# The nine-way maximum of a neighbourhood search: one reduction in place of a tree of eight maxima

### What does this kernel compute?

```python
center = jnp.einsum('nchw,oc->nohw', feature, w_center)
step = jax.nn.relu(jnp.einsum('nchw,oc->nohw', feature, w_step))
prob = jax.nn.sigmoid(jnp.einsum('nchw,oc->nohw', feature, w_prob))
offset = jnp.transpose(center * step, (0, 2, 3, 1))
th = jnp.minimum(jnp.round(gh[None] + offset[..., 0]), h - 1)
tw = jnp.minimum(jnp.round(gw[None] + offset[..., 1]), w - 1)
tgt = jnp.mod((th * w + tw).reshape(n, h * w).astype(jnp.int32), h * w)
sample = jax.vmap(lambda idx: grid_flat.at[idx].set(grid_flat))(tgt).reshape(n, h, w, 2)
...
sampled = _grid_sample_bilinear(feature, ngrid)
proped = sampled * prob + feature * (1.0 - prob)
return feature * prob + proped * (1.0 - prob)
```

### What was edited?

For a group of the main size the nine planes now lie side by side: the ninth (`spare`) is moved to the end of the first buffer of `obuf`, just ahead of the eight planes in the second. One `tensor_reduce` over a view with the nine planes innermost (a stride of 400 elements) takes the maximum, and writes it to `win`, whose windows have been read by then. `keep` reads it from there. The tail group keeps its tree. The instruction that makes `e[6]` in `keep` is now issued for the tail group only, where alone it is used. The number of steps that a group adds to its semaphore goes from 7 to 4, for the tail group it is 8.

```diff
-NEAR_STEPS = 7
+NEAR_STEPS = 4
+NEAR_TAIL_STEPS = 8
...
-        spare = near_at[:, taken + 2 * step_n:taken + 3 * step_n]
+        spare = near_at[:, ROWS * W - step_n:ROWS * W]
+        assert taken + 2 * step_n <= ROWS * W - step_n
+        nine = obuf[:, :, :].rearrange("q k n -> q (k n)")[:, ROWS * W - step_n:ROWS * W + 8 * step_n].rearrange(
+            "q (k i) -> q i k", k=SIDE * SIDE)
...
                 def begin(group, steps):
 
-                    nr.n = (group + (GROUPS + 1) * p) * NEAR_STEPS + steps
+                    nr.n = group * NEAR_STEPS + (GROUPS * NEAR_STEPS + NEAR_TAIL_STEPS) * p + steps
...
                     do(*found)
+                    if n == N_MAIN:
+                        nr.done(nc.vector.tensor_reduce(win[:, 0:step_n], nine, AX.X, ALU.max))
+                        nr.wait()
+                        return
                     do(*[tt(e[a], e[a], e[c], ALU.max) for a, c in pairs])
                     do(*[tt(e[a], e[a], e[a + 2], ALU.max) for a in (0, 4)])
                     do(tt(e[0], e[0], e[4], ALU.max))
...
                 def keep(group, n):
                     e = planes_of(n)
+                    top = of_images(win, n) if n == N_MAIN else e[0]
...
-                    begin(group, 5)
+                    begin(group, 2 if n == N_MAIN else 5)
...
-                    do(ts(e[1], e[0], 0.0, -BIG, ALU.is_equal, ALU.mult),
-                       ts(e[2], e[0], float(SELF), None, ALU.not_equal),
-                       ts(e[3], e[0], 0.0, None, ALU.is_gt),
-                       tt(e[4], e[0], grid(near_pos, n), ALU.add),
-                       tt(e[5], e[0], grid(near_src, n), ALU.add),
-                       ts(e[6], e[0], float(AROUND_CODE), float(AROUND_SHIFT), ALU.is_equal, ALU.mult))
+                    do(ts(e[1], top, 0.0, -BIG, ALU.is_equal, ALU.mult),
+                       ts(e[2], top, float(SELF), None, ALU.not_equal),
+                       ts(e[3], top, 0.0, None, ALU.is_gt),
+                       tt(e[4], top, grid(near_pos, n), ALU.add),
+                       tt(e[5], top, grid(near_src, n), ALU.add))
                     if n == N_TAIL:
+                        do(ts(e[6], top, float(AROUND_CODE), float(AROUND_SHIFT), ALU.is_equal, ALU.mult))
                         tt(e[1], e[1], e[6], ALU.add)
```

### What did one profiled run look like?

How to read it: one execution, slowest core, us unless ns; L and a number is a source line. 1 busy time by engine, 2 the same in 40 slices (tenths; PEclk the granted TensorE clock), 3 DMA queues, 4 the chain that set the end, 5 groups by cost and what they waited for, 6 DMA issues and landing times.

```text
span 2233.2 us, 27396 instructions
## 1 busy us (share of the span) xinstructions
PE 1779.8 (80%) x9000; PEld 1065.8 (48%) x9000; DVE 1741.2 (78%) x2670; ACT 1285.2 (58%) x1566; POOL 333.4 (15%) x307
## 2 busy tenths in 40 slices
PE   6999899978688798832688878888888888888886
PEld 3555455545354455421454445444444544455553
DVE  4544755586676755489999988999999999999998
ACT  6866666567465566521466555656656556655554
POOL 0000000030000524410456255400000000000000
PEclk9999999999799899966899998999999999999998
DMA  7999999999799999983799999999999999999996
GB/s 301 387 393 407 396 399 394 411 375 357 269 365 377 373 394 403 402 308 98 302 425 423 426 426 426 424 429 430 430 429 428 429 428 428 428 429 428 427 428 263
DMA packets 168827, 864.94 MB, mean 387 GB/s; under 512 B 27725, under 2 KB 76638, under 8 KB 117520
## 3 DMA queue, kind: packets, MB, share of 16 engines
q1 hardware_dynamic: 144624, 689.07, 77.2%
q10 hardware_dynamic: 14400, 163.85, 17.3%
q0 software_dynamic: 9696, 10.68, 1.5%
HBM read 516.95 MB, written 349.73 MB: 388 GB/s over the span
## 4 chain that ended last, share of the span: by engine, by line
DMA 34%; PE 27%; DVE 23%; issue 10%; SPq 4%; ACT 2%; DVEq 0%; ACTq 0%; POOLq 0%
DMA fbuf<-sampled_rows 18%; DMA ring<-x 12%; PE ps_a L650 6%; DVE obuf L1278 5%; PE ps_a L621 5%; PE ps_b L657 5%; DVE obuf L1270 4%; PE ps_b L591 3%; PE ps_b L621 3%; PE ps_a L601 3%; DVE first_only L1278 3%; DVE first_only L1270 2%; DMA steps<-obuf 2%; PE ps_b L601 1%; SPq L404 1%
## 5 line engine op out<-in xcount | busy, mean ns | idle before, releaser
L743 ACT ACTIVATE zbuf<-ps_b 128x800 f32<-128x800 f32 x400 | 329.1, 823 | 511.8 <-PE ps_b L657 503.5
L650 PE MATMUL ps_a<-ident,fbuf 128*128 128x128 f32 x2500 | 377.2, 293 | 292.4 <-DMA fbuf<-sampled_rows 140.2
L657 PE MATMUL ps_b<-ring,w_gt 128*128 128x400 f32 x1600 | 599.3, 521 | 2.5 <-ACT zbuf L743 2.3
L650 PEld LDWEIGHTS ps_a<-ident,fbuf 128*128 128x128 f32 x2500 | 286.1, 147 | 416.7 <-DVE obuf L1270 222.1
L657 PEld LDWEIGHTS ps_b<-ring,w_gt 128*128 128x128 f32 x1600 | 300.8, 198 | 250.0 <-ACT zbuf L743 84.7
L746 ACT ACTIVATE zbuf<-zbuf,mhalf 128x800 f32<-128x800 f32 x400 | 385.1, 963 | 13.0
L1270 DVE TENSOR_TENSOR obuf<-ps_a,ring 128x640 f32<-128x640 f32 x335 | 263.6, 820 | 47.8 <-PE ps_a L650 33.0
L724 ACT COPY fbuf<-ps_a 128x1024 f32<-128x1024 f32 x200 | 199.5, 1016 | 120.7 <-PE ps_a L621 120.7
L621 PE MATMUL ps_a<-first_only,mix 128*128 128x512 f32 x532 | 252.7, 608 | 10.4 <-ACT first_only L690 9.7
L1278 DVE SCALAR_TENSOR_TENSOR obuf<-zbuf,obuf 128x3200 f32<-128x3200 f32 x67 | 234.0, 3493 | 6.8
L1281 DVE TENSOR_TENSOR obuf<-ring,obuf 128x3200 f32<-128x3200 f32 x67 | 233.9, 3492 | 2.3
(11 more groups left out here) (190 smaller groups left out, 1678.2 us busy)
## 6 DMA issues: line engine op xcount, KB each, us to landing
ring<-x SPq DMA_DIRECT2D x200, 1600.0 KB, 19.9
fbuf<-sampled_rows SPq DMA_DIRECT2D x100, 1600.0 KB, 24.1
sampled_rows<-fbuf SPq DMA_DIRECT2D x100, 1536.0 KB, 8.6
out<-obuf ACTq DMA_DIRECT2D x67, 1600.0 KB, 11.8
out<-first_only ACTq DMA_DIRECT2D x33, 1600.0 KB
products<-first_only SPq DMA_DIRECT2D x384, 25.0 KB
first_only<-products SPq DMA_DIRECT2D x48, 200.0 KB, 6.1
obuf<-steps SPq DMA_DIRECT2D x24, 303.0 KB, 8.1
```

The costliest lines, as they stand in the source:

```text
L650: mm = pe.transpose(flat[:, r * P:(r + 1) * P], sampled[:, j * PART + r, :], ident[:, :])
L657: mm = pe.matmul(ps_b[:, (j % 2) * 2 + h, 0:W], w_gt[:, :], f[:, j * HALF + h, :], start=True, stop=True)
L743: nc.scalar.activation(rows, ps_b[:, (j % 2) * 2:(j % 2) * 2 + HALF, 0:W], ACT.Sigmoid).then_inc(s_sg, 1)
```

### How long did it take before?

| | before |
|---|---|
| time, median of 3 | 2230.82 us (2228.06 to 2231.12) |
| the profiled execution, its own time | 2234.79 us |
| its span in the trace | 2233.2 us |
| PE busy | 1779.8 us, 80% |
| VectorE (DVE) busy | 1741.2 us, 78%, 2670 instructions |
| ScalarE (ACT) busy | 1285.2 us, 58% |
| GpSimd (POOL) busy | 333.4 us, 15% |
| DMA | 864.94 MB, mean 387 GB/s |

### What did the forecast say?

VectorE was taken to bound the drain, loads and TensorE to hide most of the first pass, and DMA to fill the third stage. Savings of 1.5 and 0.4 us took 1.9 off 2230.8: 2229.0 us, range 2224.5 to 2234.5.

### Faster or slower?

The kernel needs nearly the same time, 0.18% more.

| | before | after |
|---|---|---|
| time, median of 11 runs each | 2231.95 us (2228.06 to 2234.32) | 2235.96 us (2235.25 to 2238.26) |
| ratio after to before | | 1.0018, 95% interval 1.0011 to 1.0026 |
| the profiled execution, its own time | 2234.79 us | 2235.48 us |
| DVE busy in it | 1741.2 us, 2670 instructions | 1761.8 us, 2574 instructions |

The change made the kernel slower by 4.0 us, with an interval of 2.5 to 5.8 us. VectorE has 96 instructions fewer, eight for each of twelve groups, and is busy 20.6 us longer. The two profiled executions differ by 0.7 us only, because the one of before was 2.8 us above its own median; so the medians give the size of the loss, and the traces its place.

What follows compares the result with a forecast made beforehand.

Steps and rivals of the forecast that it cites:

- That the search matters in the drain: Two main groups are searched in the drain, VectorE busy 50.02 of 54 us; each microsecond counts, 1.5 us saved.
- the third stage keeps its own length: Third stage, at a DMA share of 0.99, runs with its own length, so time saved ahead of it should stay.
- The size of the reduction: Main group's search on VectorE: 3600 elements in 3.90 us, 3.94 with the wait, against the tree's 4.38; saves 0.44 us.
- the rival: Reduction at half rate from stride or result changes: 7.7 us, groups 3.0 us longer, kernel about 2240 us; no separate chance.
- The instruction left out of `keep`: In `keep` of each main group, one instruction fewer on VectorE saves 0.29 us.
- What lies on the path: Two searches of the drain, 1.5 us, and one tree of the first pass at 714.73 us, 0.4 us.
- the sum of the forecast: Whole kernel: savings on the path total 1.9 us off 2230.8, giving 2229.0 us.
- The likeliest case: Whole kernel: effect smaller than 0.2%, 4.5 us, chance 0.76; faster by more 0.13, slower by more 0.11.

### Why was the prediction wrong?

Forecast was a kernel 1.9 us faster; it became 4.0 us slower (2.5 to 5.8). The main cause: the single reduction was slower than the tree of eight maxima that it replaced, because it reads its elements 400 apart. It took 6.2 to 6.4 us where the tree took 4.38 us. The same reduction over packed elements took 3.90 us. The loss was 1.6 us for each group, and it was paid in the two groups searched in the drain, between the first pass and the third stage, and perhaps in a third group of the first pass. With only the order of the planes changed, so that the nine values of a result lie side by side, the reduction took 3.90 us inside the kernel too, and the kernel was at 0.9998 (0.9989 to 1.0007) of the one before in place of 1.0018 (1.0011 to 1.0026).

**That the search matters in the drain: right.** There VectorE is busy nearly all the time and nothing hides it. The chain of waits shows 11.83 and 11.92 us for the two groups before and 13.44 and 13.48 us after, 3.17 us more together. With the reductions of these two groups made twice, 12.4 us of work, the stretch from the first plane of the drain to the third stage grew by 12.25 us (from 57.59 to 69.84 us), and the kernel grew by 13.4 us more. With the tree put back in these two groups alone, the same stretch took 53.72 us, and the kernel was at 1.0003 (0.9994 to 1.0012) of the one before. The forecast that the third stage keeps its own length held as well: it took 1178.4 to 1180.4 us in five traces, wherever it started.

**The size of the reduction: this is the step that failed.** The prediction took 1.043 ns for an element and 143 ns of start from two reductions over contiguous elements, 352 ns for 200 and 2752 ns for 2500, and came to 3.90 us for 3600. For packed elements that is exact: 3.90 us were measured for 1, 40, 100 and 400 results. For elements 400 apart it was carried over without a row that showed it. At the changed kernel's layout the same 3600 elements took 6.19 us by themselves, 6.05 us without the start or 1.68 ns for each, 1.6 times the 1.043 ns of a packed one. The sign turned here: -0.44 us for a group, by the forecast, became +1.9 us (6.29 and 6.23 against 4.38). The SBUF — State Buffer page of the Trainium skill, in its note on SBUF cachelines, says that an access which crosses to a new 16-byte line pays a penalty and that two hits in a line are needed for full rate. The trace agrees: 3.90 us with elements 8 bytes apart, 6.53 us with 16 bytes. The same note of the Trainium skill gives 4 float32 elements as how far one can stride for free. A step of 4 elements took 6.53 us here, so for this reduction the measured reach is 2, with 3 not tried. The Vector Engine (DVE) Microarchitecture Reference of the Trainium skill, under Measured stream behaviour on trn2, has a two-source program in which one source hops 4 KiB at every element, at 1.73 ns per column; the 1.68 ns here, with hops of 1600 bytes, are near it. An estimate from that page's figure, 3600 columns at 1.73 ns, is 6.2 us.

**That the reduction might be slow was the rival, with the sign right and the size too large.** It named the stride and the 400 results as two possible reasons, and 7.7 us. The stride was the reason and the results cost nothing: 400 packed results of nine took what one result of 3600 took. With 1.6 us lost for each group and not 3.0, 4.0 us was measured and not 9.

**The instruction left out of `keep`: right.** It was forecast at 0.29 us a group. With the tree put back in the drain but without that instruction, the stretch from the first plane to the end of `keep` should be 11.92 - 0.29 = 11.63 us in the second search; the start of the planes at 1029.69 us and the start of the next step at 1041.33 us give 11.64 us. It is part of the result: 1.9 - 0.3 = 1.6 us lost for each group.

**What lies on the path: three groups were forecast, two were shown, the third stays open.** The third is a search of the first pass, near 714 us. It is on the chain before and after, and from its first plane to TensorE's next matmuls on the chain it took 25.82 us with the tree and 26.96 us with the reduction. A second kernel with the tree there took 25.52 us, and two more with the reduction 26.90 and 26.89 us; so 1.1 to 1.4 us of its loss reach TensorE. Whether they reach the end can't be told: the drain began at 994.5 and 998.0 us in the two traces with the tree there, and at 996.2, 998.0 and 1000.2 us in the three with the reduction. With the tree put back in the drain, all ten changed searches of the first pass together cost 1.3 us (-0.7 to 3.3), though ten of twelve parts of the 20.6 us of added busy time are theirs, 17 us. With the true size of the reduction the sum of the forecast gives 3.2 us for the drain and 0 to 1.6 us for the first pass, 3.2 to 4.8 us; 4.0 us (2.5 to 5.8) was measured.

The likeliest case, given 0.76, was an effect within 0.2%. It was 0.18%, with an interval of 0.11 to 0.26%, so which side of 0.2% it lies on is not settled. The time of 2235.96 us lies above the range, which ended at 2234.5 us, and on the other side of the time before. The range was built round the packed rate, with the strided one as a remote case.

### What carries over to other kernels?

Price an instruction by a row with the same access pattern, not only the same operation and the same count. Here one reduction in place of eight maxima would have saved 0.44 us at the packed rate, and reading its elements far apart cost 2.3 us. Planes that lie side by side bring such reads with them. With the nine values of each result written next to each other the reads were packed, but the scattered writes took back the gain, and the kernel came out where it started (0.9998, 0.9989 to 1.0007).

Where an effect of a few microseconds must be placed, make it larger there: three microseconds drowned in the spread of the runs, twelve did not. And compare the stretches of the traces, not only the whole times.

### What did the runs show of the hardware?

- VectorE, float32 in SBUF, 3600 elements of a partition reduced to 400 results: 3.90 us with elements 4 or 8 bytes apart, 6.53 us at 16 and 20 bytes, 6.58 at 32, 6.19 at 64, 6.86 at 160, 6.53 at 400 and 6.19 us at 1600. Beyond 8 bytes the price is not ordered by distance; with runs of 90 elements 160 bytes apart it rose to 7.09 us. Why those differ was not examined.
- The number of results of a reduction has no price: 400, 100, 40 or 1 result over 3600 packed elements all took 3.90 us.
- A copy of 3600 elements took 2.04 us packed and 3.22 us with reads 1600 bytes apart: 0.33 ns more for each element, where the reduction paid 0.64 ns (6.19 against 3.90 us).
- A `tensor_scalar` of 400 elements that writes to every ninth element takes 0.38 us of VectorE's time in a row of nine (3.39 us), against 0.29 us with packed writes (2.6 us).
